# One fused forward pass on one core: wide state products, lag rows stored by offset, the router's exp moved ahead, 64-column output projections, patch weights in pairs

**Profile.** How to read it: one execution, slowest core, us unless ns; L and a number is a source line. 1 busy time by engine, 2 the same in 40 slices (tenths; PEclk the granted TensorE clock), 3 DMA queues, 4 the chain that set the end, 5 groups by cost and what they waited for, 6 DMA issues and landing times. The chain is left out here.

```text
span 1658.1 us, 18134 instructions
## 1 busy us (share of the span) xinstructions
PE 1407.3 (85%) x4920; PEld 737.9 (45%) x4920; DVE 1165.5 (70%) x1623; ACT 835.0 (50%) x1481; POOL 984.1 (59%) x981
## 2 busy tenths in 40 slices
PE   8796888888888878878888888888777899999869
PEld 4353444444444434534444444444343333349632
DVE  1315999999999983369999999999834544412265
ACT  0456666656656642566666666666323444511234
POOL 1004999999999990059999999999920000200000
PEclk9998999999999999979999999999996899998779
DMA  7003444444444430034444444444220500001000
GB/s 298 0 1 89 115 114 116 115 113 116 116 113 115 118 87 2 0 98 116 114 115 117 114 114 115 117 113 116 79 53 26 74 1 1 1 1 47 0 5 24
DMA packets 98524, 132.21 MB, mean 80 GB/s; under 512 B 21604, under 2 KB 97124, under 8 KB 97380
## 3 DMA queue, kind: packets, MB, share of 16 engines
q1 hardware_dynamic: 98430, 131.13, 30.5%
HBM read 127.39 MB, written 3.70 MB: 79 GB/s over the span
## 5 line engine op out<-in xcount | busy, mean ns | idle before, releaser
L979 ACT ACTIVATE psum<-big,mw 128x367 f32<-128x367 f32 x768 | 430.8, 567 | 374.6 <-DVE big L1252 374.4
L508 PE MATMUL psum<-nb,cst 128*128 128x367 f32 x768 | 312.7, 512 | 93.9 <-POOL nb L376 90.3
L1252 DVE TENSOR_TENSOR_SCAN big<-psum,big 128x367 f32<-128x367 f32 x384 | 343.9, 937 | 0.2
L508 PE MATMUL psum<-big,cst 128*128 128x367 f32 x768 | 283.1, 486 | 40.4 <-DVE big L1219 40.4
L357 POOL TENSOR_TENSOR hn<-big,hn 128x734 f32<-128x734 f32 x96 | 152.2, 1585 | 238.4 <-DVE big L1192 238.4
L1252 DVE TENSOR_TENSOR_SCAN big<-psum,big,hn 128x367 f32<-128x367 f32 x256 | 249.4, 975 | 27.1 <-issue 22.4
L508 PEld LDWEIGHTS psum<-nb,cst 128*128 128x128 f32 x768 | 126.0, 191 | 273.4 <-POOL nb L376 242.8
L376 POOL TENSOR_TENSOR nb<-big,hn 128x367 f32<-128x367 f32 x256 | 226.3, 913 | 3.0 <-DVE big L1252 2.5
L376 POOL TENSOR_TENSOR big<-big,hn 128x367 f32<-128x367 f32 x256 | 226.8, 915 | 1.2 <-issue 0.5
L508 PEld LDWEIGHTS psum<-big,cst 128*128 128x128 f32 x768 | 144.9, 192 | 142.4 <-issue 55.0
L357 POOL TENSOR_TENSOR hn<-dtu,hn 128x734 f32<-128x734 f32 x96 | 160.2, 1669 | 0.0
(11 more groups left out here) (226 smaller groups left out, 1964.0 us busy)
## 6 DMA issues: line engine op xcount, KB each, us to landing
hn<-bc_rows SPq DMA_DIRECT2D x448, 183.5 KB, 3.2
big<-bc_rows SPq DMA_DIRECT2D x128, 183.5 KB, 3.1
big<-in_x SPq DMA_DIRECT2D x4, 2176.0 KB, 18.7
big<-qk_rows SPq DMA_DIRECT2D x2, 1024.0 KB, 10.0
mw<-in_mw SPq DMA_DIRECT2D x2, 852.0 KB, 18.0
big<-in_e SPq DMA_DIRECT2D x1, 1682.5 KB, 7.0
qk_rows<-hn SPq DMA_DIRECT2D x1, 1408.0 KB
big<-in_e SPq DMA_DIRECT2D x1, 1364.0 KB, 8.2
```

The source lines that it names most:

```text
L508: nc.tensor.matmul(bank(half), ident, prod[j % 4], start=(n == 0), stop=(n == NS - 1)).then_inc(y_acc, 1)
L979: nc.scalar.activation(decay_bank(32 * S + j), dt_[S % 2][:, half * TC:(half + 1) * TC], ACT.Exp, scale=col(l, M_A + half * NS + n)).then_ ...
L1252: nc.vector.tensor_tensor_scan(HB[:, j, :], decay_bank(32 * S + j), driven[:, half * TC:(half + 1) * TC], 0.0 if first else HB[:, j, TC - ...
```

**Old kernel.**

| what | value |
|---|---|
| median of 3 runs (lowest, highest) | 1657.69 us (1654.04, 1665.9) |
| the profiled execution: own time, span | 1659.9 us, 1658.1 us |
| busy: PE, DVE, ACT, POOL | 1407.3, 1165.5, 835.0, 984.1 us |
| mean granted TensorE clock, share of full | 0.942 |
| VectorE scans, L1252, all 768 | 710.3 us |
| GpSimd products L376 (768) and drives L357 (192) | 671.2 and 312.4 us |
| patch weights on PE, L809, from 5.54 us on | 13.83 us |
| first patch matmul L822 starts | 20.86 us |
| first router: last VectorE step ahead of the exp, L1314, at | 1270.39 us |
| first router: a 32x512 cast on VectorE, L1342, during GpSimd's memset L399 | 3.43 us, later ones 0.42 us |
| last lag copy on POOL (L406, 8 copies of 1.10 us) ends | 1424.91 us |

**Reference program.**

```python
def reference(x, txt, ...):                      # 4 batches, 1101 tokens, 64 features
    h = concat([patch_rfft(x) @ W.T, txt])       # patches of 16, stride 8, 1024 of the tokens
    h = h + mamba2(layernorm(h))                 # two selective-scan layers, D = 256, N = 16
    h = h + moe8(layernorm(h))                   # 8 experts, softmax over the top two logits, GELU
    h = h + spectral(layernorm(h))               # 64-state linear recurrence, 48 filters, 8 lags
    return h + moe6(layernorm(h))                # 6 experts, three-layer ReLU networks

def selective_scan(u, dt, A, Bm, Cm, Dp):        # per layer, per state n of 16
    dA = exp(dt[..., None] * A)
    dBu = (dt * u)[..., None] * Bm[:, :, None, :]
    h_t = dA_t * h_(t-1) + dBu_t                 # the scan
    y_t = sum_n h_t[n] * C_t[n]                  # state products, summed over n
    return y + u * Dp
```

**Patch.** The products of a state become one 734-wide GpSimd instruction instead of two of 367, with two wide buffers. The rows for the lag taps are stored by offset inside a 16-token block, so that a tap reads contiguous columns; GpSimd fills them with 20 copies instead of 8. ScalarE takes the router's exp ahead of eight PSUM copies, and three GpSimd memsets and a copy wait until the router's weights are split. The output projections become 64-column tiles, two of them in different column halves of the array, with the bp loop unrolled. The patch weights take two frequencies per matmul.

```diff
--- before.py
+++ after.py
@@ -101,19 +101,19 @@
             return big2[:, cut[0] - n:cut[0]]
         dbu = [scan_buffer(UW) for _ in range(2)]
         csb = [scan_buffer(TC) for _ in range(2)]
-        prod = [scan_buffer(TC) for _ in range(2)]
+        prod = [scan_buffer(UW)]
         ssm = [scan_buffer(TC) for _ in range(2)]
         dt_ = [scan_buffer(UW) for _ in range(2)]
         dtu = [scan_buffer(UW), sb("dtu1", [128, UW])[:, :]]
...
-        hn2 = sb("hn2", [128, max(SLOTS * SW, BATCH * AW + 2 * CB)])
+        hn2 = sb("hn2", [128, max(SLOTS * SW, BATCH * CB * (NC + 1))])
         dbup = [hn2[:, 1113 * i + 4:1113 * i + 4 + UW] for i in range(2)]
         spare_rows = [hn2[:, at:at + TC] for at in (738, 1851, 2230, 2597, 2964, 3343, 3710, 4077)]
         csb += spare_rows[0:4]
         bsb, ssm = spare_rows[4:7], ssm + spare_rows[7:8]
-        LG = hn2[:, 0:AW * BATCH].rearrange("p (q b w) -> p q b w", q=2, b=2)
+        LG = hn2[:, 0:BATCH * CB * (NC + 1)].rearrange("p (q b i c) -> p q b i c", q=2, b=2, i=CB)
         nb = sb("nb", [128, 9 * TC])
         sq = [nb[:, i * TC:(i + 1) * TC] for i in range(3)]
         lnv = [nb[:, (3 + i) * TC:(4 + i) * TC] for i in range(3)]
@@ -121,7 +121,7 @@
         sqz = [big2[:, i * TC:(i + 1) * TC] for i in range(3)]
         xdt = nb[:, 3 * TC:3 * TC + UW]
         spl = nb[:, 6 * TC:6 * TC + UW]
-        prod += [nb[:, 2 * TC:3 * TC], nb[:, 8 * TC:9 * TC]]
+        prod += [nb[:, 0:UW]]
         cst = sb("cst", [128, C_SIZE])
         ident, center, mean = (cst[:, 128 * i:128 * i + 128] for i in range(3))
         selc, vec = cst[:, 384:416], cst[:, 416:416 + V_SIZE]
@@ -184,10 +184,10 @@
         def wx(l):
             return mw[l][:, W_X:W_X + 256].rearrange("p (k m) -> p k m", k=2)
 
-        def wo(l, half, par):
-
-            at = W_O + 192 * half + 64 * (1 - par)
-            return mw[l][:, at:at + 128]
+        def wo(l, half):
+
+            at = W_O + 192 * half + 64
+            return mw[l][:, at:at + 64]
 
         def bank(i, n=TC):
             return psum[:, 512 * i:512 * i + n]
@@ -368,13 +368,14 @@
                         drive(S + (n + 2) // NS, (n + 2) % NS)
                     g = NS * S + n
                     pool.wait_ge(cload[g % 6], 16 * (g // 6 + 1))
-                    for half in range(2):
-                        j = 2 * n + half
-                        if 32 * S + j >= 4:
-                            pool.wait_ge(y_acc, 32 * S + j - 3)
-                        pool.wait_ge(scanned, 32 * S + j + 1)
-                        nc.gpsimd.tensor_tensor(prod[j % 4], HB[:, j, :], csb[g % 6],
-                                                ALU.mult).then_inc(hc_done, 1)
+                    j = 2 * n
+                    if 32 * S + j >= 4:
+                        pool.wait_ge(y_acc, 32 * S + j - 2)
+                    pool.wait_ge(scanned, 32 * S + j + 2)
+                    nc.gpsimd.tensor_tensor(
+                        wide(prod[n % 2]), HB[:, j:j + 2, :],
+                        csb[g % 6].unsqueeze(1).broadcast_to([128, 2, TC]),
+                        ALU.mult).then_inc(hc_done, 2)
         @block.gpsimd
         def _(pool):
             nc.gpsimd.memset(hn2[:, :], 0.0).then_inc(zeroed, 1)
@@ -384,6 +385,7 @@
             pool.wait_ge(z_updated, 15)
             nc.gpsimd.memset(wtok, 0.0).then_inc(wtok_zero, 1)
 
+            pool.wait_ge(wt_split, 4 * WPARTS)
             nc.gpsimd.memset(big1[:, 2728:2728 + 2 * F * SS], 0.0).then_inc(qb_zero, 1)
             pool.wait_ge(qb_zero, 1)
             nc.gpsimd.memset(kx[64:128, 4:8, :], 0.0).then_inc(kx_zero, 1)
@@ -396,16 +398,21 @@
             pool.wait_ge(decay16_ready, 1)
             nc.gpsimd.memset(decay16[:, :, 0:1], 0.0).then_inc(decay16_ready, 1)
             pool.wait_ge(qk_stored, 16)
-            nc.gpsimd.memset(hn2[:, 0:BATCH * AW], 0.0).then_inc(lg_zero, 1)
+            nc.gpsimd.memset(hn2[:, 0:BATCH * CB * (NC + 1)], 0.0).then_inc(lg_zero, 1)
             pool.wait_ge(lg_zero, 1)
             for bp in range(2):
                 pool.wait_ge(normed, 21 + 3 * bp + 3)
+                even, rest = CB * (NC - 1), TOK - CB * (NC - 1)
                 for q in range(2):
-                    for tap in range(2):
-                        at = CL - 1 + tap
-                        nc.gpsimd.tensor_copy(LG[64 * tap:64 * tap + 64, q, bp, at:at + TOK],
-                                              Z[64 * q:64 * q + 64, bp * TOK:(bp + 1) * TOK]
-                                              ).then_inc(lg_ready, 1)
+                    z = Z[64 * q:64 * q + 64, bp * TOK:(bp + 1) * TOK]
+                    zi = z[:, 0:even].rearrange("p (c i) -> p i c", i=CB)
+                    lo, hi = LG[0:64, q, bp], LG[64:128, q, bp]
+                    nc.gpsimd.tensor_copy(lo[:, :, 1:NC], zi).then_inc(lg_ready, 1)
+                    nc.gpsimd.tensor_copy(lo[:, 0:rest, NC], z[:, even:TOK]).then_inc(lg_ready, 1)
+                    nc.gpsimd.tensor_copy(hi[:, 1:CB, 1:NC], zi[:, 0:CB - 1]).then_inc(lg_ready, 1)
+                    nc.gpsimd.tensor_copy(hi[:, 0, 2:NC + 1], zi[:, CB - 1]).then_inc(lg_ready, 1)
+                    nc.gpsimd.tensor_copy(hi[:, 1:rest + 1, NC], z[:, even:TOK]
+                                          ).then_inc(lg_ready, 1)
             pool.wait_ge(h_att, TAP_ADDS + 6)
             nc.gpsimd.memset(wtok, 0.0).then_inc(wtok_zero, 1)
 
@@ -505,7 +512,7 @@
                 if n == 0 and S > 0:
 
                     pe.wait_ge(gated, 2 * S + half - 1)
-                nc.tensor.matmul(bank(half), ident, prod[j % 4], start=(n == 0),
+                nc.tensor.matmul(bank(half), ident, prod[n % 2][:, half * TC:(half + 1) * TC], start=(n == 0),
                                  stop=(n == NS - 1)).then_inc(y_acc, 1)
                 if n == SKIP_AT:
 
@@ -543,15 +550,16 @@
         def out_pe(pe, l):
             pe.wait_ge(gated, 2 * SLOTS * (l + 1))
             pe.wait_ge(da_ready, 384 * (l + 1))
-            with pe.Fori(0, 2) as bp:
+            for bp in range(2):
                 for c in range(3):
                     pe.wait_ge(z_updated, 6 * l + 3 * bp + c - 2 + 3)
-                    for i in range(4):
-                        par, half = i // 2, i % 2
-                        slot = 6 * bp + 3 * par + c
-                        last = nc.tensor.matmul(bank(c), wo(l, half, par),
-                                                SG[:, ds(slot * UW + half * TC, TC)],
-                                                start=(i == 0), stop=(i == 3))
+                    for half in range(2):
+                        for par in range(2):
+                            slot = 6 * bp + 3 * par + c
+                            last = nc.tensor.matmul(
+                                psum[64 * par:64 * par + 64, 512 * c:512 * c + TC], wo(l, half),
+                                SG[:, slot * UW + half * TC:slot * UW + half * TC + TC],
+                                start=(half == 0), stop=(half == 1), skip_group_check=True)
                     last.then_inc(outp_ready, 1)
 
         def spread_pe(pe, use):
@@ -731,18 +739,20 @@
                         parts.append((kf, max(2 * m + 1, i0), last + 1))
                     for w, lo, hi in parts:
                         for q in range(2):
-                            base = CL - 1 + lo - 2 * m
+                            row = lo - 2 * m
                             cols = at + 2 * NC * (lo - i0)
                             done = nc.tensor.matmul(
                                 psum[64 * q:64 * q + 64, cols:cols + 2 * NC * (hi - lo)],
-                                w[:, m, :], tap_view(q, base, hi - lo), start=(m == 0 and lo == i0),
+                                w[:, m, :], tap_view(q, row, hi - lo), start=(m == 0 and lo == i0),
                                 stop=False, skip_group_check=True)
                 done.then_inc(taps_mm, 1)
 
-            def tap_view(q, base, n):
-                at = q * 2 * AW + base
-                rows = hn2[:, at:at + 2 * AW].rearrange("p (b w) -> p b w", b=2)[:, :, 0:CB * NC]
-                return rows.rearrange("p b (c i) -> p i b c", i=CB)[:, 0:n]
+            def tap_view(q, row, n):
+
+                back = 1 if row < 0 else 0
+                row += CB * back
+                return LG[:, q, :, row:row + n, 1 - back:1 - back + NC].rearrange(
+                    "p b i c -> p i b c")
 
             def mix_states():
 
@@ -787,7 +797,7 @@
                         last.then_inc(f_out, 1)
 
             pe.wait_ge(qk_loaded, 128)
-            pe.wait_ge(lg_ready, 8)
+            pe.wait_ge(lg_ready, 20)
             for b in range(6):
                 if b == 4:
                     pe.wait_ge(v_copied, 18)
@@ -805,11 +815,12 @@
         def _(pe):
 
             pe.wait_ge(w18_loaded, 16)
-            for f in range(F):
-                last = nc.tensor.matmul(psum[0:64, f * PATCH:(f + 1) * PATCH], wt18[:, f, :], dftm,
```

(18 more changed lines are left out.)

**Effect.** The kernel now needs 4.5% less time.

The changed kernel takes 1583.26 us (median of four runs, 1580.55 to 1585.67), against 1657.22 us before (four runs too): 0.9545 of the time, 95% interval 0.9506 to 0.9585, 74 us less. The profiled execution is the slowest of the four, 1585.67 us, with a span of 1583.9 us.

What follows compares the result with a forecast made beforehand. GpSimd was taken to pace the two scan layers, with VectorE next at 4% to spare. Scans 27, projections 11, taps 17, router 9 and patch weights 4 sum to 68 us less: 1590 us, 1570 to 1615 in 8 of 10 cases.

Steps and rivals of the forecast that it cites:

- The scans: Two scan layers: one wide GpSimd product saves 0.1 us on each of 384 states, about 38 us; 27 us taken.
- The bound of 38 us: Scan layers: VectorE comes next with 4% to spare, so of 950 us of scanning at most 38 can go.
- The lag taps: Taps outside the scans: without the strided read they fall from 40.02 us to 22 to 24, 17 us less.
- The longer GpSimd copies: Copies that fill the lag rows: they end before the taps start; no cost counted.
- The projections: Output projections: 12 pairs of 64-column matmuls take 9.3 us a layer instead of 15.11, 11 us less over two layers.
- The router: Router: 6 us from the exp and the VectorE step after it, 3 us from the cast behind the memset; 9 us.
- The patch weights: Start of the kernel: patch weights halve from 13.83 us, but inputs then arrive just in time; 4 us less.
- The rival that had been named: Scans: whole products delay TensorE's B rows, VectorE loses 115 us, time near 1700 us; slower by over 1%: 0.03.

**Why the prediction was right in the time, and where its steps missed.**

The forecast was 1590 us, and the kernel takes 1583.26: faster by 4.5%, as argued, with the largest part from the scans. Its terms, set against the two traces:

**The scans: right in the mechanism, too small in size.** The forecast took GpSimd for the engine that sets the pace of the two scan layers, counted 0.1 us saved on each of 384 states, 38 us, put what can go before VectorE takes over at the same 38 us, and took 27 of them, as handovers would keep the rest. The layers lost 17.6 and 19.4 us, 37.0 us in all, half of the 74 us: this is the main cause of the result, one GpSimd product of 734 columns a state instead of two of 367. GpSimd's busy time fell by 26.6 us in the first layer (475.84 to 449.23), 0.14 us a state and not 0.1, since a product of 734 columns pays the start of an instruction once: products of 367, 600 and 734 columns took 922, 1359 and 1613 ns (medians of one form, in three kernels), by an estimate from these 1.9 ns a column and some 0.2 us whatever the width. Of the 53.5 us that GpSimd saved in the two layers 37.0 shortened them, about 70%, which is near the share that the forecast had let through (27 of 38). Putting the two products of 367 columns back, with everything else of the change left in, gave 1616.99 us and a first layer of 480.7 us, as long as before.

The bound of 38 us was too low. It was read from 100 us in the middle of the scans, in which VectorE was idle for 4.3 us; over the whole first layer it was idle for 28.1 of 480.4 us. With GpSimd's products cut from 734 to 600 columns, 46.6 us less work for it in a layer, the layer fell by another 8.7 us to 454.1, of which VectorE was busy for 447.64: 26 us a layer below the kernel before, 53 us in two. That the 37.0 us came out beside the bound is chance.

**The lag taps: right, 20.3 us instead of 17.** The forecast blamed the strided read, 16 elements apart, for matmuls that ran at almost twice the experts' cost per column (1.7 times by its own figures, 1.46 us for a pair of 414 columns and 0.77 us for one of 367). The taps fell from 40.02 to 19.74 us, and storing the rows the old way in the changed kernel made them 39.8 us again, at the same clock and instruction count. The longer GpSimd copies that fill the rows (eight of about 2 us in place of 1.1) end 9.9 us before the taps begin, so the taps did not wait for them, as forecast. The Trainium skill, "SBUF — State Buffer", section "Door 1: The DMA port swizzle", says that an access that moves on to another 16-byte line pays for it, so that four fp32 elements is as far as one can stride for free. The trace agrees in direction, 888 ns for a 414-column matmul at 16 elements and 510 ns for the same one contiguous.

**The projections: 15 us saved in them instead of 11.** The forecast priced a pair of 64-column matmuls in two column halves of the array at the experts' 0.77 us (which makes 11.6 us). They took 7.67 us a layer for 12 pairs, 0.64 us a pair, which is what one 128-column matmul cost before (15.11 us for 24, 0.63 each): the second matmul of a pair added next to nothing. With the old projections back they took 15.11 us a layer again, and the kernel 1594.71 us.

**The router: right, as far as the traces show.** The forecast gave 6 us to the exp that no longer waits for the copies, with the VectorE step behind it, and 3 us to a cast no longer held up by GpSimd's memset; 6.4 and 3.0 us went. The step behind the exp fell from 3.19 to 0.18 us and the cast from 3.43 to 0.42 us, with GpSimd idle beside them. No run put the order of the exp or the place of the memsets back alone. The Trainium skill, "SBUF — State Buffer", section "SBUF: two separate sides", describes the pair of ports that VectorE and GpSimd share as a lock which a GpSimd instruction, or a VectorE instruction of certain kinds, holds for its whole length. Both rows agree with it, being long only beside a GpSimd copy of 3.86 us and a memset of 3.81.

**The patch weights: the step that failed.** The forecast let half as many matmuls take half of 13.83 us. They took 13.83 us again: each of the 32 loads twice the columns, and it is the columns that cost. With half of the columns left out, and as many matmuls as in the changed kernel, they took 7.00 us. The Trainium skill, "TensorE: Matmul & The Clock Gate", section "LDWEIGHTS (loading the stationary operand)", counts a load by its columns whatever the rows. Here the same 4096 columns cost 13.83 us as 64 matmuls and as 32. The rest of this step, that inputs would then arrive just in time, could be seen only with the short weights: TensorE waited 3.4 and 3.0 us for the inputs, and the scans began 3.2 us earlier than in the changed kernel. Four kernels with all the weight columns began theirs up to 2.2 us earlier too, so 1 to 3 us of this are the weights'.

**What no term foresaw: about 6 us given back around the norms and the experts.** The two projections saved 7.4 us each, of which 6.4 and 4.4 were left where the second scan layer and the router start, and the stretch of the experts, with the norm and the filter's first part behind them, became 2.2 us longer. In the norms behind the second projections the granted clock was 0.82 on the mean, against 0.89 before, and TensorE was busy for 26.9 us instead of 23.7. That the shorter projections cause it was tested and fell: with the two short products back, and with the products cut to 600 columns, both with the short projections kept, these norms took 38.08 and 38.17 us at 0.90, as long as before (38.14). The profiled execution of the changed kernel was the slowest of its four (1585.67 us, median 1583.26), so part of the 6 us may be that one execution's; why its clock was lower there stays open.

So the time came out since a scan term 10 us too small and taps and projections 7 us too small were offset by a patch term of 4 us that brought nothing and by the unforeseen losses: 68 us were forecast and 74 measured. That the misses offset one another is luck. The rival that had been named was that a product which comes whole holds TensorE's B rows (which the scans' drives need) back and makes VectorE wait; its price of 115 us, less the 41 us of the parts outside the scans, makes some 1732 us, not the 1700 given for it. It did not come: VectorE's idle time in the scans fell from 4.3 to 1.6 us in the 100 us looked at, and with two short products that TensorE still had to await whole, a layer took 480.7 us against 480.4 before.

**What to carry to other kernels.**

Where two engines share a loop, compare their busy times over one stretch: the gain from relieving the busier one ends where the other one's busy time lies, here some 450 us a layer, and that busy time is better read over the whole loop than from its middle. An estimate should stay short of the bound: with the two tied at 449 us the layer took 462.8 us, and with GpSimd another 46.6 us lighter still 454.1. Before halving a count of small matmuls, ask what each of them pays for: here loads that carry twice the columns cost twice as much, and nothing was won. Differences of a few microseconds in short stretches such as these norms are no evidence for or against an edit until another build with the same code there, or a second profile, shows the same.

**What the runs showed of the hardware that was not expected.**

The two norms between the second projections and the router took 36.63 to 41.20 us in the changed kernel and its five edits, with VectorE's, ScalarE's and GpSimd's busy time equal to 0.02 us, and the length went with the granted clock (0.94 to 0.82): TensorE was busy for 22.32 us in the shortest and 26.90 in the longest, which is the whole difference. None of the edits touches this stretch, so two profiles can lie up to 4.6 us apart here though nothing in the stretch was changed.

At the very start the profile's granted clock reads 1.00, but the weight loads do not run at it. The changed kernel's patch weights, the router's logits, and the second router's logits, by stretch, all loads of 128 columns:

```profile
5.40:19.20 13.80, 13.80 (x64) 13.70 (x64) 0.00 (x0) 0.00 (x0) 0.00 (x0) 1.00 1.00 423
...
1209.00:1217.00 8.00, 7.80 (x37) 7.77 (x37) 0.14 (x1) 0.00 (x0) 0.00 (x0) 0.50 0.01 2
```

```profile
1494.00:1498.20 4.20, 4.19 (x36) 4.09 (x36) 0.00 (x0) 0.00 (x0) 0.00 (x0) 0.99 0.00 0
```

They take 216 ns each (13.80 us over 64), 218 ns at a granted 0.50 (7.86 us over 36 in the chain that ended last; the stretch above leaves off their end) and 116 ns at 0.99 (4.19 over 36). The first pace is that of the lower level, 1.2 GHz. The input transfers beside it are not the reason: the first patch matmuls, right behind the patch weights, load their weights every 0.85 us up to 26.26 us and every 0.43 us from 27.03 us on, with transfers at 434 GB/s and a reading of 1.00 on either side:

```profile
25.41 0.24 PEld L833 LDWEIGHTS psum<-big 128*64 128x64 f32 x2 [0.62 <-issue]
26.26 0.24 PEld L833 LDWEIGHTS psum<-big 128*64 128x64 f32 x2 [0.62 <-issue]
...
27.46 0.14 PEld L833 LDWEIGHTS psum<-big 128*64 128x64 f32 x2 [0.29 <-issue]
27.89 0.14 PEld L833 LDWEIGHTS psum<-big 128*64 128x64 f32 x2 [0.29 <-issue]
```

So the reading of 1.00 ahead of the first change of the clock should not be taken at its word.
